# Decay rows loaded in their own pair's turn, behind the weight loads, in a Mamba-2 and quantised-FFN kernel

**Profiler page.** One profiled execution on the slowest core, in us unless ns is written; L12 is line 12 of the kernel. 1 busy time (PEld: TensorE's weight loads), 2 busy tenths in 40 slices (PEclk: granted clock), 3 DMA queues, 4 the chain that ended last, 5 costly groups with the idle time before them and its releaser, 6 DMA issues.

```text
span 1827.8 us, 33699 instructions
## 1 busy us (share of the span) xinstructions
PE 1663.6 (91%) x9952; PEld 1398.7 (77%) x9952; DVE 1288.7 (71%) x2261; ACT 994.8 (54%) x2002; POOL 810.3 (44%) x510
## 2 busy tenths in 40 slices
PE   3698989988998889999999989999899998998989
PEld 3477778877787777887788777877788777887777
DVE  4867775677757777487866877578765787568874
ACT  3546563466535665266744666366653766357652
POOL 2715552255612665055631656136550565226650
PEclk8799999999999999999999999999999999999999
DMA  4143330233302333033311333024320333023321
GB/s 157 36 123 98 108 85 29 60 94 90 90 17 75 86 97 85 8 103 99 95 54 32 110 102 90 17 75 114 98 64 27 91 108 97 28 69 91 109 66 46
DMA packets 97037, 142.63 MB, mean 78 GB/s; under 512 B 36160, under 2 KB 36160, under 8 KB 96896
## 3 DMA queue, kind: packets, MB, share of 16 engines
q1 hardware_dynamic: 97024, 142.48, 27.6%
HBM read 137.09 MB, written 5.34 MB: 78 GB/s over the span
## 4 chain that ended last, share of the span: by engine, by line
PE 35%; ACT 26%; DMA 13%; issue 10%; SPq 7%; DVE 6%; ACTq 1%; DVEq 0%; POOL 0%; POOLq 0%
PE ps L1005 19%; DMA w_raw<-w_in_dram 12%; ACT ps L514 12%; PE ps L832 10%; SPq L236 5%; ACT L540 4%; DVE em L744 3%; ACT L505 3%; ACT xT L412 2%; ACT wo_hi L535 1%; ACT w_hi L402 1%; PE ps L936 1%; ACT zs L540 1%; PE ps L886 1%; PE ps L851 1%
## 5 line engine op out<-in xcount | busy, mean ns | idle before, releaser
L309 POOL TENSOR_TENSOR w_lo<-w_raw,w_hi 128x512 fp32r<-128x512 f32 x150 | 194.3, 1298 | 903.2 <-ACT w_hi L402 561.4
L832 PE MATMUL ps<-xn_hi,w_hi 128*128 128x512 f32 x1184 | 490.6, 414 | 32.8 <-POOL w_lo L309 19.9
L832 PE MATMUL ps<-xn_hi,w_lo 128*128 128x512 f32 x1184 | 469.7, 397 | 0.0
L832 PE MATMUL ps<-xn_lo,w_hi 128*128 128x512 f32 x1184 | 469.6, 397 | 0.0
L514 ACT ACTIVATE ps<-rows,vec 128x128 f32<-128x128 f32 x1024 | 308.0, 353 | 30.9 <-DVE em L744 29.9
L402 ACT ACTIVATE w_hi<-w_raw 128x512 fp32r<-128x512 f32 x150 | 93.7, 630 | 401.2 <-DMA w_raw<-w_in_dram 401.2
L615 DVE SCALAR_TENSOR_TENSOR xT<-ps,cpar,xT 128x512 f32<-128x512 f32 (+3 forms) x390 | 291.4, 747 | 16.4 <-ACT xT L406 7.2
L832 PEld LDWEIGHTS ps<-xn_hi,w_hi 128*128 128x128 f32 x1184 | 228.8, 193 | 77.8 <-issue 35.7
L832 PEld LDWEIGHTS ps<-xn_hi,w_lo 128*128 128x128 f32 x1184 | 226.9, 192 | 51.5
L832 PEld LDWEIGHTS ps<-xn_lo,w_hi 128*128 128x128 f32 x1184 | 228.7, 193 | 41.9
L791 DVE TENSOR_TENSOR y_lo<-ys,y_hi 128x512 fp32r<-128x512 f32 x128 | 95.5, 752 | 168.9 <-ACT y_hi L554 168.9
(11 more groups left out here) (144 smaller groups left out, 2565.3 us busy)
## 6 DMA issues: line engine op xcount, KB each, us to landing
w_raw<-w_in_dram SPq DMA_DIRECT2D x150, 256.0 KB, 3.7
yoff<-exp_cumsum SPq DMA_DIRECT2D x128, 224.0 KB, 3.5
rows<-cumsum_rows SPq DMA_DIRECT2D x65, 256.0 KB, 3.6
wo_raw<-w_out_dram SPq DMA_DIRECT2D x64, 256.0 KB, 2.6
rows<-cumsum_rows SPq DMA_DIRECT2D x65, 192.0 KB, 3.8
rows<-cumsum_rows SPq DMA_DIRECT2D x65, 128.0 KB, 3.6
rows<-cumsum_rows SPq DMA_DIRECT2D x65, 64.0 KB, 3.7
pair_vectors<-ys SPq DMA_DIRECT2D x1, 2112.0 KB, 6.4
```

The source lines that it names most:

```text
L309: eng.tensor_tensor(w_lo[slot][:, :], w_raw[slot][:, :], w_hi[slot][:, :].bitcast(F32), ALU.subtract).then_inc(lo_ready[slot], 1)
L832: ins = eng.matmul(dst[:, h, :], w[slot][:, kt * P:(kt + 1) * P], a[:, kt, h * HALF:(h + 1) * HALF], start=(kt == 0 and n == 0), stop=(kt ...
```

**Timings so far.**

- time, median of 3: 1828.53 us (1827.06 to 1830.06)
- the profiled execution: 1829.56 us, its span 1827.8 us
- TensorE busy (matmuls): 1663.6 us, 91% of the span
- VectorE busy: 1288.7 us, 71%
- ScalarE busy: 994.8 us, 54%
- GpSimd busy: 810.3 us, 44%
- chain that ended last, by engine: PE 35%; ACT 26%; DMA 13%; issue 10%; SPq 7%; DVE 6%
- chain, the lines of loads: DMA w_raw<-w_in_dram 12%; SPq L236 (row loads) 5%
- idle before the projections' matmuls (L832, xn_hi with w_hi): 32.8 us, 19.9 of it ended by w_lo of GpSimd
- granted TensorE clock, mean: 0.978

**Reference program.**

```python
zxbcdt = hidden_states @ in_proj_w.T                 # gate, x, B, C, dt
xBC = silu(causal_conv(xBC, conv_w) + conv_b)         # 4 taps
dt = softplus(dt + dt_bias);  xs = x * dt
Ac = chunk(-exp(A_log) * dt);  A_cumsum = cumsum(Ac)
L = exp(segment_sum(Ac))                              # lower triangle of decays in a chunk
Y_diag = einsum('bcihn,bcjhn->bhcij', C, B) * L @ xs
new_states = decayed sum over chunks of B^T (decay_states * xs)
Y_off = (C @ states) * exp(A_cumsum)
y = (Y_diag + Y_off + D * x) * silu(gate)
y = y * rsqrt(mean over group(y * y) + EPS) * norm_w
return x + y @ out_proj_w.T + x_ffn @ dequantised(w_ffn).T + b_ffn
```

**Patch.** The four loads of `rows` for a pair move from the end of the turn before to the pair's own turn, behind its two weight loads, its conv parameters and its vectors, and ahead of the loads of wo_raw and yoff. They still wait for both decays of the pair before; `e_ready` starts at START (2), so that the wait passes in the first turn. The set of rows that was loaded ahead of the loop, the one that was loaded for no pair in the last turn, and the last wait for it are gone.

```diff
@@ block.sync
             sp.wait_ge(scratch_out, 16 * (SUB + 2))
             sp.wait_ge(mask_step, 6)
-            load_rows(0)
             with sp.Fori(0, GROUPS) as g:
...
                         sp.wait_ge(res_added, START + q)
                         sp.dma_start(vec[par][:, :], vec_d[:, bass.ds(q * VEC, VEC)]).then_inc(vec_in[par], 16)
 
+                        sp.wait_ge(e_ready, START + q * 2)
+                        load_rows(q)
+
                         sp.wait_ge(bias_added, 8)
                         sp.wait_ge(wo_hi_ready, START + q)
                         sp.wait_ge(wo_lo_ready, START + q)
...
                                          ecs_d[bass.ds(q * 2 + h, 1), CH:].to_broadcast([HEAD_DIM, SEQ - CH])).then_inc(yoff_in, 16)
-
-                        sp.wait_ge(e_ready, q * 2 + 2)
-                        load_rows((q + 1) % PAIRS)
...
-            sp.wait_ge(rows_in, 16 * SUB * (PAIRS + 1))
             sp.wait_ge(out_done, 8 * 16)
@@ block.scalar
             nc.scalar.sem_inc(z_ready, START)
+            nc.scalar.sem_inc(e_ready, START)
@@ block.vector
-                            dve.wait_ge(e_ready, q * 2 + h + 1)
+                            dve.wait_ge(e_ready, START + q * 2 + h + 1)
```

**Outcome.** The edit saved 7.7% of the run time.

The changed kernel takes 1686.81 us (1685.6 to 1687.71, 4 runs), the kernel before 1827.8 us on the same chip (1825.81 to 1830.06): a ratio of 0.9228, 95% interval 0.9212 to 0.9244, 141 us faster. The profiled executions have spans of 1827.8 and 1684.9 us, 142.9 us apart.

A forecast was written before the change was run, and what follows sets the result against it. The prediction took TensorE to bound the kernel: nearly all of 100.1 us before the transposes and some 10 us of w_lo waits, less a few for VectorE, about 106 us, so 1722 us, range 1700 to 1755.

The forecast's parts named there:

- That the weights were late because they stood behind the rows' wait and issues: SyncE's turn: without the decay wait and row issues ahead, weights go out about 5.1 us earlier, near 814.9.
- earliness beyond that point buys nothing: SiLU of xT: starts 3.6 us earlier, more than the idle time before the transposes; the rest buys nothing.
- That the late weights cost time through the SiLU of xT, which the transposes wait for: ScalarE waits 5.65 us for weights, so its SiLU starts at 826.93, though its taps ended at 823.29.
- That the idle time before the transposes vanishes: TensorE's 100.1 us before the transposes of xT, about 1.56 us a pair, should vanish.
- the 106 us that the prediction added up: Whole gain: nearly all of 100.1 us, some 10 us of w_lo waits, less a few microseconds for VectorE.
- Its second term: Matmuls waiting for w_lo: some 10 of the 19.9 us saved.
- waits for VectorE grew: Waits on VectorE that appear after the change: a few microseconds taken off the gain.
- That TensorE set the pace of the turns before, so that its idle time is what the change is worth: The 64 turns: TensorE, busy for 91% of the span, sets the pace; removed idle time gives about 106 us.
- That one turn stands for all: SyncE and ScalarE times read in one turn, 814.83 to 826.93 us; idle before transposes about 1.56 us a pair.
- The rival of the prediction: Turn's start: rows land late, decays wait some 2 us a pair, about 1850 us; chance of slower 0.04.

The follow-up runs named there:

- the kernel with the rows moved: The kernel before, with each pair's decay rows and vectors read from the place of the pair 24 further on, modulo 64: 1829.27 us, one run.

**Why the gain was right in kind and too small in size.**

The measured outcome is 1686.81 us, 141 us less than before. The main cause: in the kernel before, ScalarE's loop of a turn was closed through a weight load that SyncE issued behind the decay rows, and this loop, 18.9 to 20.2 us long, set the time; with the weights ahead, a turn takes TensorE's own work, 17.0 us. The 56 turns between transposes of one group give 65.65 + 64.42 = 130.1 us, and the edges of the groups, the start and the end 12.8 us more.

*That the weights were late because they stood behind the rows' wait and issues: right.* They went out 5.2 us after yoff and now do 0.4 us after it. With the wait for the decays left ahead of them and only the four row issues behind them, the kernel took 1686.47 us, the whole gain. 2.3 us of earliness were enough, as TensorE then became the bound; that earliness beyond that point buys nothing was in the prediction.

*That the late weights cost time through the SiLU of xT, which the transposes wait for: right as far as it goes.* With all loads as in the kernel before and only ScalarE's split of those weights moved behind that SiLU, the kernel took 1701.49 us, 125 us less than before. That also shuts out the transfers themselves as the source of these 125 us. But what else ScalarE does behind the split was freed by the same edit, the next decays in the end, and the chain below runs through them and not through the transposes.

*That the idle time before the transposes vanishes: right.* It went from 100.1 us to nothing, and TensorE's idle time in all fell by 108.4 us, near the 106 us that the prediction added up. That they are so near is in part luck. Its second term, 10 us less waiting for w_lo of GpSimd, did not come: those are two waits ahead of the loop, 19.9 us before and 20.7 us after. In its place eight waits for VectorE's yoff went, 12.9 us, one behind the last turn of each group, and waits for VectorE grew by some 4 us (y_lo, 1.2 to 5.4 us), as the prediction allowed for.

*That TensorE set the pace of the turns before, so that its idle time is what the change is worth: wrong, and this is the step that failed.* The sum took what the wait was worth from the idle time of TensorE, busy for 91% of the span. That would hold if TensorE's work took as long before as after; it took 34.5 us longer, about 23 us of it by the granted clock (0.978 of full in the span before, 0.990 after; an estimate from the two). The critical chain of the kernel before in one turn shows what set the pace (start, length, what):

```profile
820.00 3.72 DMA w_raw<-w_in_dram
...
825.15 1.28 ACT L540
...
826.93 1.05 ACT xT L412
827.98 0.49 ACT zs L540
828.47 0.52 ACT w_hi L402
829.01 1.28 ACT L505
...
830.46 1.61 ACT ps L514 x6
...
832.92 1.24 DVE em L744
...
834.49 2.12 ACT ps L514 x7
...
836.82 0.35 SPq L236
...
839.55 3.23 DMA w_raw<-w_in_dram
```

From one weight load to the next, 19.55 us, TensorE does not occur. A weight load, split, table load, SiLU, table load, decays, VectorE's scores, decays, row issues, and the next load: that ring closes on itself. In 42 of the 56 turns the chain holds nothing of TensorE. TensorE had slack in the ring, and part of the slack went into running slower. Two turns of group 4, one behind the other; the clock is third from the end, TensorE's busy time the number behind the length:

```profile
847.48:866.71 19.23, 18.68 (x116) 15.78 (x117) 14.77 (x29) 12.35 (x28) 11.46 (x7) 0.91 0.35 95
866.71:885.88 19.17, 17.40 (x116) 14.54 (x117) 15.82 (x29) 12.95 (x29) 11.49 (x7) 1.00 0.38 102
```

The same 116 matmuls, turns of the same length, and 0.55 us of idle time in the first against 1.77 us in the second: its idle time understates the room that the ring left. How the clock fell, in a turn of group 2 by stretches:

```profile
449.50:452.40 2.90, 0.00 (x0) 0.00 (x0) 2.90 (x3) 2.89 (x5) 0.52 (x1) 1.00 0.21 35
452.50:454.00 1.50, 1.50 (x9) 1.50 (x10) 0.92 (x3) 1.48 (x2) 0.88 (x1) 0.58 0.22 82
454.00:456.00 2.00, 2.00 (x6) 1.59 (x6) 1.82 (x4) 1.99 (x8) 2.00 (x2) 0.50 0.00 0
456.00:458.00 2.00, 2.00 (x10) 1.58 (x9) 1.07 (x1) 0.82 (x3) 1.73 (x2) 0.96 0.06 7
```

After an idle stretch of 3.0 us the granted clock fell to 0.50, 1.2 GHz, and the work behind it was stretched. Part of what would else be waiting then stands in the profile as busy. A part was also paid: in this turn, as in eleven others in which the clock fell, TensorE's transposes and slowed projection are in the chain, for 5 us or more (in two more turns TensorE is in the chain without a fall). Seven filler matmuls in the gap of every pair held the clock at 2.4 GHz but for two falls and filled the idle time down to 17.7 us. The turns then took 9.3 us less in all, and the kernel 1833.26 us, no less than before: neither the clock nor the idle time of TensorE was the main cost, the ring was. The other way round, the changed kernel with a gap of 1.8 us put back on TensorE had the idle time of the kernel before (99.3 us before the transposes) and took 1791.67 us, 35 us less.

*That one turn stands for all: also wrong, a part of the same step.* The stretch from 800 us that the prediction read lies in the fourth group. Turns there took 18.9 us in the mean, in groups 1 to 3 20.2 us: those 21 turns saved 3.1 us each, the later 35 saved 1.8 us each. In groups 1 to 3 the idle time before the transposes was 46.4 us in all, and 65.65 us were to be had; in groups 4 to 8 it was 53.7 us, and 64.42 us were. With the ring read over the groups, the sum would have been the length of the turns less TensorE's work, about 130 us with the 17.0 us of the kernel after, and some for the edges. The kernel before alone gives nearly that: its turn from 809.32 to 828.13 us, at full clock, is 18.81 us long with 1.67 us idle, so 17.1 us of work, and 21 * (20.17 - 17.14) + 35 * (18.86 - 17.14) is about 124 us.

The rival of the prediction, rows that land late so that decays wait for them, did not come about: the row issues end at 812.12 and the next decays start at 820.93 us, released by VectorE's ys and not by the rows. Of ScalarE's 76.7 us of idle time before decays, VectorE ended 75.7.

The Trainium skill, Perfetto Trace Analysis, Identifying the Most-Contended Engine, says that the busy share of matmuls is a poor measure of how close TensorE is to its limit. This trace agrees: a busy share of 91% (1663.6 us) looked like 164.2 us of room at most and hid 34.5 us more. The Trainium skill, TensorE: Matmul & The Clock Gate, What's actually happening, has the throttled state as the default, which activity releases; the fall to 0.50 behind the idle stretch of 3.0 us agrees with that.

**What to carry to other kernels.**

Where an engine waits in every turn of a loop, take the gain from the length of the turn less the work of the engine that will bind next, at full clock, not from the idle time in the profile: a slower clock can show waiting as busy time. Find the ring that closes on itself in the critical chain over a whole turn, in more than one part of the run, as turns can differ. In an issuing engine's program, put loads that have no reason to wait ahead of those that must; or take the late load's consumer out of the way of the work behind it, which here gave 125 of the 141 us.

**What the runs showed of the hardware.**

The place of a small internal source in DRAM mattered: with the rows and vectors of the first 24 pairs the turns took about 20.1 us, with the others 18.9 us, wherever in the run they came, and weight loads issued right behind those rows landed about 1 us later (4.5 against 3.4 us in the median); in the kernel in which they went out behind the wait for the decays but ahead of the rows they took 2.7 us in either part.

A gap of TensorE of 3.0 us in group 2 was followed by a fall of the clock to 1.2 GHz (the gaps before the transposes in groups 1 to 3 were up to 3.1 us, 2.2 us in the mean); with gaps of 1.8 us in 56 turns of another kernel the clock stayed at 2.4 GHz all through the loop. The length of a gap alone does not decide: in the kernel before, the clock also fell behind gaps of 1.94 us (at 847.48 us) and 2.00 us (at 1476.19 us) and not behind one of 2.17 us (at 1724.14 us), and in the kernel with the rows moved it stayed up behind one of 3.33 us (at 1504.90 us). With the fillers, two falls were left in the loop instead of thirteen, and the turns took 9.3 us less, where the busy time that the clock had added is estimated at 23 us over the whole span: the ring hid the larger part of it.

VectorE's wo_lo took 1286 ns in the kernel before and 744 ns in the kernel after, in all 64 turns. Before, it ran beside GpSimd's w_lo (806.22 and 805.69 us in one turn), after, it did not (815.75 and 813.39 us, w_lo done at 814.67). In six kernels it went with the overlap: 1.29 us in those whose wo_lo ran beside w_lo, 0.74 us in the four in which it ran beside nothing of GpSimd. But not all of VectorE's work is slower beside GpSimd: three taps took 2.31 us at 815.00 us, beside its product of ys and zs, and 2.31 us at 820.98 us, without. That the overlap is the cause was not tested, and nothing is shown to have waited for it.
